# Sigmoid gates of an RWKV stage rewritten with exponential and logarithm on one table set

## The chip, the cores and the metric

The kernel runs on the 8 cores of one Trainium2 chip, in one launch. Each core works for itself: there is no exchange between cores. The metric is the device time of the slowest core, in microseconds. Three runs of the kernel before gave a median of 585.93 us.

## The reference, cut to what matters

The model has two layers. The first is causal attention (16 heads of 8) with a mixture of 64 experts; the change doesn't touch it. The second begins with four RWKV blocks over 2 sequences of 1024 tokens, 128 channels wide, and ends with a mixture of 8 experts. The change lies in the four blocks:

```python
for l in range(L):                      # L = 4
    h = layernorm(x, ln1_w[l], ln1_b[l]); hh = time_shift(h)
    ...                                 # xk, xv, xr mix h and hh
    k, v = xk @ Wk[l].T, xv @ Wv[l].T
    sr = sigmoid(xr @ Wr[l].T)
    rwkv = sr * wkv(time_decay[l], time_first[l], k, v)
    x = x + rwkv @ Wo[l].T
    h = layernorm(x, ln2_w[l], ln2_b[l]); hh = time_shift(h)
    kf = square(relu(xk @ Wck[l].T))    # 128 to 512 channels
    x = x + sigmoid(xr @ Wcr[l].T) * (kf @ Wcv[l].T)
```

`wkv` is a recurrence over the tokens; its output in each step is `(e1 * aa + e2 * v) / (e1 * bb + e2)`.

## The kernel before, in words

Cores 0 to 3 work on the first sequence and 4 to 7 on the second. Every core computes the RWKV blocks for all 1024 tokens of its sequence; only from the last block's end on does it keep to its own 256 tokens. `stage_rwkv` (L1240 on) is the last stage of the kernel. Activations stand with channels on the 128 partitions and tokens along the free side.

The stage works in units: u = 2 * layer + half, eight units of 512 tokens (HS), each in two chunks q = 0, 1 of 256 (CQ). A unit has a time part (norm, keys, values and receptance, the scans, the output product) and a channel part (norm, `up`, relu and square, `down`, gate). The engines' programs are written out by hand, one `body(u)` per engine, which interleaves the time part of unit u with the channel part of unit p = u - 1. In u = 1 to 6 both are there; these are called full units below. u = 0 stands apart ahead of the loop. In u = 7 there is only the time part; the last channel part (OWN_UNIT = 6) runs on a core's own 256 tokens in `last_experts`. Within one engine the order is fixed; between engines there are counting semaphores.

ScalarE's `body(u)` in order: the logarithms of the denominators (`log_den`, L1717), the square of the next norm's chunk 0 (`ln_square`, L98), the inverses (`inverse`, L1724: the exponential of minus the logarithm), the rest of the norms (L105 logarithm, L111 exponential), the copies of v, then `relu` and `square_relu` (L1731, L1737) of the channel part between the exponentials of the decays (`decay`, L1713). After relu(p,1,1) comes `time_sigmoid` (L1742) on both chunks at once, 128x512 from PSUM into `gates[:, 0:2]`; then relu(p,1,2); then `channel_sigmoid` (L1746) into `gates[:, 2:4]`; then relu(p,1,3) and the last square; and at the end a table load written by hand (`load_act_set`, L73), which brings back the set that holds exponential and logarithm. The load for the sigmoids is put in by the compiler ahead of the first Sigmoid; relu, square and copy need none. A relu's square follows one relu later: `square_relu` of n = 6 comes behind relu(1,3), and n = 7 behind that.

TensorE's `body(u)`: the norms' centre and variance products (L83, L90), `output` (L1499), `keys`, `values`, `receptance` (L1477 to L1493), `up` (L1512), `gate` (L1535, L1536) and `down` (L1519). A product of 256 columns in f32 runs as two passes in the records. The end of a body is down(0,0), up(1,2), up(1,3), down(0,1), down(1,0), down(0,2), down(1,1), down(0,3), down(1,2), down(1,3); each `down(q,j)` waits for the square of n = 4q + j. Behind it the next body begins with `time_centre(u + 1, 0)`, which needs the new residual of chunk 0. Where TensorE would have little to do, `keep_busy` issues filler products whose results nobody reads: 18 in u = 1 before the first variance, 50 in u = 7 before the output product.

VectorE's `fractions(u)` (L1956): n2 = e2 * v, the denominators den = bb + e2 in two chunks (L1961), num = n2 + aa, num times the time gates (L1967), and then `gated(u - 1, q)`: channel gate times the `down` product (L1988), added to the residual (L1990). `finish` (L1976) multiplies num by the inverse of the denominator at the start of the next body.

```python
def inverse(u, q):
    act.wait_ge(wkv_act, after_act(u, f"log_{q}"))
    act.activation(den..., den..., ACT.Exp, scale=-1.0, bias=den_bias[:, 0:1])
```

SyncE loads weights two layers ahead, and GpSimd multiplies them with the mixing vectors (L1420 to L1431). Neither is touched.

Of the kernel before, what the change touches and what calls it, by code (L numbers as in the profile page):

```python
# [6 lines left out]
ALU = mybir.AluOpType  # L7
# [26 lines left out]
EXP_LN_SET = 6  # L34
# [1201 lines left out]
TOP_EXPONENT, DEN_SHIFT = 25.0, 12.0  # L1236


def stage_rwkv(nc, G, A, out):
# [7 lines left out]
    DVE_STEPS = ("pp_0", "pp", "gap", "e2b", "e1b", "e2", "num", "aa", "bb", "n2", "den_0", "den_1",  # L1247
                 "num_n2", "num_gate", "rw_0", "rw_1")
    ACT_STEPS = ("e2b", "e1b", "e2", "log_0", "log_1", "inverse_0", "inverse_1")
# [7 lines left out]
    with ExitStack() as ctx:  # L1257
# [25 lines left out]
        own_nought, time_sig = mem.sem("rw_own_nought"), mem.sem("rw_time_sig")  # L1283
# [4 lines left out]
        cr_psum, sig_done = mem.sem("rw_cr"), mem.sem("rw_sig")  # L1288
# [82 lines left out]
        with nc.Block() as block:  # L1371
# [321 lines left out]
            def _(act):  # L1693
# [21 lines left out]
                def log_den(u, q):  # L1715
                    act.wait_ge(wkv_dve, after_dve(u, f"den_{q}"))
                    act.activation(den[:, chunk(q, CQ)], den[:, chunk(q, CQ)], ACT.Ln, scale=math.exp(-DEN_SHIFT))\  # L1717
                        .then_inc(wkv_act, 1)
# [20 lines left out]
                def time_sigmoid(u):  # L1739
                    act.wait_ge(r_psum, 2 * u + 2)  # L1740
                    at = 0 if u else 4
                    act.activation(gates[:, 0:2, :], banks[:, at:at + 2, 0:CQ], ACT.Sigmoid).then_inc(time_sig, 1)  # L1742

                def channel_sigmoid(u, n):
                    act.wait_ge(cr_psum, min(2 * u + 2, 2 * OWN_UNIT + 1))
                    act.activation(gates[:, 2:2 + n, :], banks[:, 2:2 + n, 0:CQ], ACT.Sigmoid).then_inc(sig_done, 1)  # L1746

                def last_experts():
                    log_den(UNITS - 1, 0)
                    log_den(UNITS - 1, 1)  # L1750
                    inverse(UNITS - 1, 0)
                    inverse(UNITS - 1, 1)
                    ln_square(act, G, ln_mid, 0, W)
                    ln_log(act, G, ln_mid, 0, W)
                    ln_exp(act, G, ln_mid, 0, W)
                    for j in range(4):
                        relu(OWN_UNIT, 0, j)
                    square_relu(OWN_UNIT, 3)
                    channel_sigmoid(OWN_UNIT, 1)
                    load_act_set(nc, act, EXP_LN_SET)  # L1760
                    ln_square(act, G, ln_own, 1, OWN)
                    ln_log(act, G, ln_own, 1, OWN)
                    ln_exp(act, G, ln_own, 1, OWN)
                    act.wait_ge(shifted, 1)
                    act.activation(logit[:, :, :], logit[:, :, :], ACT.Exp).then_inc(exp_done, 1)
                    for k in range(2):
                        act.wait_ge(gu_psum, 2 * k + 2)
                        act.copy(gate_s[:, k, :], g_bank[:, k, :]).then_inc(gu_kept, 1)
                    for k in range(2):
                        act.wait_ge(gu_psum, PAIRS + 2 * k + 2)  # L1770
                        act.copy(up_s[:, k, :], u_bank[:, k, :]).then_inc(gu_kept, 1)
                    act.wait_ge(chosen_turned, 1)
                    act.copy(chosen_t[:, :], logit_bank[:, :].bitcast(BF16)[0:3 * E, 0:OWN]).then_inc(chosen_kept, 1)
                    for k in range(2):
                        act.wait_ge(gu_scaled, k + 1)
                        act.activation(silu_s[:, k, :], gate_s[:, k, :], ACT.Silu).then_inc(silu_done, 1)
                    for t in range(TILES):
                        act.wait_ge(out_psum, t + 1)
                        act.copy(o_tok[:, t, :], out_bank[t][:, 0:P]).then_inc(o_kept, 1)

                def body(u):
# [34 lines left out]
                    time_sigmoid(u)  # L1816
                    if second:
                        relu(p, 1, 2)
                        channel_sigmoid(p, 2)
                        relu(p, 1, 3)  # L1820
                        square_relu(p, 7)
                    load_act_set(nc, act, EXP_LN_SET)
# [46 lines left out]
                time_sigmoid(0)  # L1869
                load_act_set(nc, act, EXP_LN_SET)  # L1870
# [5 lines left out]
            def _(dve):  # L1876
# [79 lines left out]
                def fractions(u):  # L1956
                    dve.wait_ge(wkv_act, after_act(u, "e2"))
                    dve.tensor_tensor(n2[:, :], e2[:, :], v_s[:, :], ALU.mult).then_inc(wkv_dve, 1)
                    dve.wait_ge(wkv_dve, after_dve(u, "bb"))
                    for q in range(2):  # L1960
                        dve.tensor_tensor(den[:, chunk(q, CQ)], bb[:, half(u)][:, chunk(q, CQ)], e2[:, chunk(q, CQ)], ALU.add)\  # L1961
                            .then_inc(wkv_dve, 1)
                    dve.wait_ge(wkv_dve, after_dve(u, "n2"))
                    dve.tensor_tensor(num[:, :], n2[:, :], aa[:, half(u)], ALU.add).then_inc(wkv_dve, 1)
                    dve.wait_ge(wkv_dve, after_dve(u, "num_n2"))
                    dve.wait_ge(time_sig, u + 1)
                    dve.tensor_tensor(num[:, :], num[:, :], gates[:, 0:2, :].rearrange("p q n -> p (q n)"), ALU.mult)\  # L1967
                        .then_inc(wkv_dve, 1)
# [4 lines left out]
                def finish(u, q):  # L1973
                    dve.wait_ge(wkv_dve, after_dve(u, "num_gate"))
# [8 lines left out]
                def gated(u, q):  # L1983
                    if u < 0:
                        return
                    dve.wait_ge(sig_done, u + 1)
# [53 lines left out]
                def last_experts():  # L2040
# [16 lines left out]
                    dve.wait_ge(sig_done, OWN_UNIT + 1)  # L2057
# [237 lines left out]
```

## Time and profile before

| | |
|---|---|
| runs of the kernel before | 585.93 us median of 3 (584.23 to 590.69) |
| the profiled execution's own time | 587.41 us |
| its span, slowest core (core 6) | 585.7 us |
| the other cores' spans | 571.7 to 583.6 us |
| TensorE, VectorE, ScalarE, GpSimd busy | 88%, 69%, 57%, 30% of the span |

The profile is of one execution, on the slowest core. Times in its rows are microseconds from the start of the span. A row's busy time is that of the engine's instructions, waits left out; matmuls overlap one another in the pipeline, so a run of passes steps on faster than one pass lasts. The chain of waits is followed back from the last instruction, at each step to what released it.

### The profile page before, as it was taken

How to read it: one execution, taken by the hardware profiler on the slowest of the kernel's cores; microseconds unless marked ns; L12 is line 12 of the kernel's file. 1: busy time of each engine (PE TensorE's matmuls, PEld its weight loads, DVE VectorE, ACT ScalarE, POOL GpSimd, SP SyncE). 2: the span in 40 equal slices, each digit the busy share in tenths (PEclk: the TensorE clock that was granted, in tenths of full speed). 3: DMA queues.
4: the chain of work that ended last, by engine and by line, in shares of the span. 5: the costliest groups of instructions: out<-in, count | busy, mean ns of one | idle time of the engine just before them, and what ended most of it. 6: DMA issues, size and time to landing. Idle time of an engine off the chain costs nothing. (4 is left out here: it accounts for less than half of the span.)

```text
span 585.7 us, 8077 instructions; the slowest of 8 cores (571.7 to 585.7 us)
## 1 busy us (share of the span) xinstructions
PE 518.3 (88%) x2638; PEld 344.5 (59%) x2638; DVE 404.7 (69%) x789; ACT 334.4 (57%) x630; POOL 177.7 (30%) x215
## 2 busy tenths in 40 slices
PE   7979999998989698874787999879999999998987
PEld 5744534433231476652566888648766766766976
DVE  2747899975643169763789777578877877877725
ACT  3302255663865676431654555557778878877453
POOL 5001103432560285422565666480301401000000
PEclk9857999996975989998799999989999999999999
DMA  4343360011201470189653410030001003000000
GB/s 117 103 126 83 78 149 12 11 36 41 63 8 58 98 190 1 20 163 256 235 160 103 130 55 1 25 111 1 0 7 54 1 4 92 0 1 1 2 1 9
DMA packets 27925, 38.15 MB, mean 65 GB/s; under 512 B 6466, under 2 KB 17840, under 8 KB 27440
## 3 DMA queue, kind: packets, MB, share of 16 engines
q1 hardware_dynamic: 26404, 35.99, 23.0%
q10 hardware_dynamic: 1480, 1.66, 1.1%
q8 instruction: 21, 0.34, 0.2%
q14 instruction: 20, 0.16, 0.1%
HBM read 33.85 MB, written 2.49 MB: 62 GB/s over the span
## 5 line engine op out<-in xcount | busy, mean ns | idle before, releaser
L929 ACT ACTIVATE pt<-psum 128x1024 f32<-128x1024 f32 (+3 forms) x96 | 75.8, 812 | 85.3 <-PE psum L788 84.4
L1041 DVE TENSOR_REDUCE part_max<-psum 128x1 f32<-128x512 f32 (+3 forms) x152 | 90.4, 654 | 22.4 <-PE psum L771 17.3
L863 PE MATMUL psum<-h_hi,moe_hi 128*128 128x512 f32 x132 | 55.4, 420 | 13.1 <-ACT va_g L988 13.1
L768 PE MATMUL psum<-ka,qa 72*128 72x512 bf16 (+3 forms) x192 | 60.0, 364 | 4.4 <-DMA ka<-rows_k 2.5
L988 ACT ACTIVATE va_g<-psum 128x512 f32<-128x512 f32 x66 | 39.3, 597 | 40.1 <-PE psum L865 35.2
L715 POOL TENSOR_SCALAR_AFFINE_SELECT pt<-pt 128x256 f32<-128x256 f32 x64 | 25.8, 406 | 116.5 <-ACT pt L929 116.3
L788 PE MATMUL psum<-qa,ka 75*128 75x512 bf16 (+3 forms) x192 | 52.4, 366 | 4.2 <-DMA qa<-neg_t 2.1
L127 PE MATMUL psum<-ident,centre 128*128 128x128 f32 x370 | 51.4, 299 | 4.8 <-DVE identb L295 4.0
L127 PEld LDWEIGHTS psum<-ident,centre 128*128 128x128 f32 x370 | 49.9, 214 | 7.3 <-issue 5.7
L864 PE MATMUL psum<-h_hi,moe_lo 128*128 128x512 f32 x132 | 53.3, 404 | 0.0
L865 PE MATMUL psum<-h_lo,moe_hi 128*128 128x512 f32 x132 | 52.5, 398 | 0.0
L805 PE MATMUL psum<-pt,va_g 128*32 128x512 f32 (+3 forms) x384 | 46.1, 554 | 0.5 <-POOL pt L715 0.3
L1170 DVE TENSOR_TENSOR va_g<-va_g,psum 128x512 f32<-128x512 f32 x27 | 18.4, 686 | 39.5 <-ACT va_g L988 34.2
L768 PEld LDWEIGHTS psum<-ka,qa 72*128 72x128 bf16 x192 | 19.4, 104 | 42.6 <-DVE part_max L1041 31.8
L724 POOL TENSOR_TENSOR moe_lo<-moe_raw,moe_hi 128x384 fp32r<-128x384 f32 x33 | 38.0, 1157 | 18.7 <-ACT moe_hi L1003 17.8
L863 PE MATMUL psum<-hid_parts,moe_hi 128*128 128x512 f32 x66 | 28.2, 427 | 16.8 <-DVE hid_parts L613 16.3
L863 PEld LDWEIGHTS psum<-h_hi,moe_hi 128*128 128x128 f32 x132 | 25.5, 193 | 21.7 <-issue 15.8
L1170 DVE TENSOR_TENSOR qa<-va_g,psum 128x512 f32<-128x512 f32 x39 | 26.7, 685 | 14.7 <-PE psum L865 8.8
L788 PEld LDWEIGHTS psum<-qa,ka 75*128 75x128 bf16 x192 | 16.6, 105 | 32.2 <-ACT pt L929 18.3
L613 POOL TENSOR_TENSOR hid_parts<-qa,hid_parts 128x512 fp32r<-128x512 f32 x20 | 26.0, 1301 | 30.0 <-ACT hid_parts L995 30.0
L90 PE MATMUL psum<-ln_sq,mean 128*128 128x256 f32 (+2 forms) x76 | 25.9, 429 | 8.2 <-ACT ln_sq L98 8.1
L1512 PE MATMUL psum<-mix_c,wt_c 128*128 128x256 f32 x104 | 29.5, 387 | 0.8 <-DVE mix_c L2055 0.6
(308 smaller groups left out, 1118.6 us busy)
## 6 DMA issues: line engine op xcount, KB each, us to landing
qa<-comb_rows SPq DMA_DIRECT2D x32, 256.0 KB, 6.5
ka<-comb_rows SPq DMA_DIRECT2D x32, 256.0 KB, 4.2
moe_raw<-in_moe_w SPq DMA_DIRECT2D x33, 192.0 KB, 3.5
wt_c<-in_channel_w SPq DMA_DIRECT2D x4, 512.0 KB, 3.6
qa<-rows_q SPq DMA_DIRECT2D x9, 192.0 KB
ka<-rows_k SPq DMA_DIRECT2D x9, 192.0 KB
part_od<-acc SPq DMA_DIRECT2D x16, 64.0 KB, 2.1
wmod<-in_L_wmod ACTq DMA_DIRECT2D x2, 384.0 KB, 7.5
```

Of the source, the lines that this page charges most:

```text
L127: pe.matmul(bank[:, 0:P], G.centre[:, :], G.ident[:, :], start=True, stop=True)
L724: pool.tensor_tensor(w_lo[s % RING][:, :, :], raw[s % RAWS][:, :, :], w_hi[s % RING][:, :, :].bitcast(F32), ALU.subtract).then_inc(w_split, 1)
L768: mm = pe.matmul(bank[:, nk * h:nk * (h + 1)], qa[0:ROWS, g, h0 + h, chunk(i, P)], ka[0:ROWS, g, h0 + h, k0:k0 + nk], start=True, stop=Tru ...
L788: mm = pe.matmul(score_bank[u % 2][:, k, 0:n], ka[0:ROWS + 3, g, 2 * p + k, chunk(j, P)], qa[0:ROWS + 3, g, 2 * p + k, q0:q0 + n], start=T ...
L805: mm = pe.matmul(acc_bank[32 * h:32 * h + 32, q0 - CH * c:CH], va_g[g % 2][:, j, h, :], pt[:, 2 * (q % 2) + h // 2, h % 2, 0:n], start=(j ...
L863: pe.matmul(bank[:, :], w_hi[k][:, what, :], hi, start=start, stop=False, skip_group_check=True)
L864: pe.matmul(bank[:, :], w_lo[k][:, what, :], hi, start=False, stop=False, skip_group_check=True)
L865: return pe.matmul(bank[:, :], w_hi[k][:, what, :], lo, start=False, stop=stop, skip_group_check=True)
L929: act.activation(pt[:, u % 4, :, 0:n], score_bank[u % 2][:, :, 0:n], ACT.Exp, scale=SCALE)\
L988: act.activation(sg[n % 2], gate_bank[n % 2][:, :], ACT.Silu).then_inc(silu_done, 1)
L1041: dve.tensor_reduce(part_max[:, h0:h0 + heads, slot], bank_of("fill", f)[:, 0:heads * nk].rearrange("p (h n) -> p h n", h=heads), AX_X, AL ...
L1170: dve.tensor_tensor(gu[n % GUS], sg[n % 2], up_bank[n % 2][:, :], ALU.mult).then_inc(gu_done, 1)
```

## The change

The sigmoids of the stage are no longer computed with the Sigmoid function. The receptance r is cut off at -30 first, as relu(r + 30), and then exp(-relu(r + 30) + 30) = exp(-max(r, -30)). In the time part 1 plus this exponential is multiplied into the denominator (`den_fall`), before the denominator's logarithm and its negative exponential, so that the inverse holds the gate as well, and the multiply of num by the gates falls away. `n2` moves behind the two fused operations. In the channel part the gate is exp(-ln(1 + exp(-max(r, -30)))): four activations in a row, where each waits for the one before it. The two table loads of a unit, the one ahead of the first Sigmoid and the one written by hand at the end, go; in the last channel gate (256 columns) likewise. The semaphores `time_sig` and `sig_done` are replaced by steps of `wkv_act` and by `cr_exp`.

```diff
+LOW_RECEPTANCE = -30.0
...
-    DVE_STEPS = ("pp_0", "pp", "gap", "e2b", "e1b", "e2", "num", "aa", "bb", "n2", "den_0", "den_1",
-                 "num_n2", "num_gate", "rw_0", "rw_1")
-    ACT_STEPS = ("e2b", "e1b", "e2", "log_0", "log_1", "inverse_0", "inverse_1")
+    DVE_STEPS = ("pp_0", "pp", "gap", "e2b", "e1b", "e2", "num", "aa", "bb", "den_0", "den_1",
+                 "den_fall_0", "den_fall_1", "n2", "num_n2", "rw_0", "rw_1")
+    ACT_STEPS = ("e2b", "e1b", "e2", "kept", "fall", "log_0", "log_1", "inverse_0", "inverse_1")
...
                 def log_den(u, q):
-                    act.wait_ge(wkv_dve, after_dve(u, f"den_{q}"))
+                    act.wait_ge(wkv_dve, after_dve(u, f"den_fall_{q}"))
...
-                def time_sigmoid(u):
+                def time_fall(u):
                     act.wait_ge(r_psum, 2 * u + 2)
                     at = 0 if u else 4
-                    act.activation(gates[:, 0:2, :], banks[:, at:at + 2, 0:CQ], ACT.Sigmoid).then_inc(time_sig, 1)
-
-                def channel_sigmoid(u, n):
+                    act.activation(gates[:, 0:2, :], banks[:, at:at + 2, 0:CQ], ACT.Relu, bias=-LOW_RECEPTANCE).then_inc(wkv_act, 1)
+                    act.wait_ge(wkv_act, after_act(u, "kept"))
+                    act.activation(gates[:, 0:2, :], gates[:, 0:2, :], ACT.Exp, scale=-1.0, bias=-LOW_RECEPTANCE).then_inc(wkv_act, 1)
+
+                def channel_gates(u, n):
                     act.wait_ge(cr_psum, min(2 * u + 2, 2 * OWN_UNIT + 1))
-                    act.activation(gates[:, 2:2 + n, :], banks[:, 2:2 + n, 0:CQ], ACT.Sigmoid).then_inc(sig_done, 1)
+                    now = gates[:, 2:2 + n, :]
+                    act.activation(now, banks[:, 2:2 + n, 0:CQ], ACT.Relu, bias=-LOW_RECEPTANCE).then_inc(cr_exp, 1)
+                    act.wait_ge(cr_exp, 4 * u + 1)
+                    act.activation(now, now, ACT.Exp, scale=-1.0, bias=-LOW_RECEPTANCE).then_inc(cr_exp, 1)
+                    act.wait_ge(cr_exp, 4 * u + 2)
+                    act.activation(now, now, ACT.Ln, bias=1.0).then_inc(cr_exp, 1)
+                    act.wait_ge(cr_exp, 4 * u + 3)
+                    act.activation(now, now, ACT.Exp, scale=-1.0).then_inc(cr_exp, 1)
...
                     square_relu(OWN_UNIT, 3)
-                    channel_sigmoid(OWN_UNIT, 1)
-                    load_act_set(nc, act, EXP_LN_SET)
+                    channel_gates(OWN_UNIT, 1)
                     ln_square(act, G, ln_own, 1, OWN)
...
-                    time_sigmoid(u)
+                    time_fall(u)
                     if second:
                         relu(p, 1, 2)
-                        channel_sigmoid(p, 2)
+                        channel_gates(p, 2)
                         relu(p, 1, 3)
                         square_relu(p, 7)
-                    load_act_set(nc, act, EXP_LN_SET)
...
                 decay(0, "e2", e2, 1.0)
-                time_sigmoid(0)
-                load_act_set(nc, act, EXP_LN_SET)
+                time_fall(0)
...
                 def fractions(u):
                     dve.wait_ge(wkv_act, after_act(u, "e2"))
-                    dve.tensor_tensor(n2[:, :], e2[:, :], v_s[:, :], ALU.mult).then_inc(wkv_dve, 1)
                     dve.wait_ge(wkv_dve, after_dve(u, "bb"))
                     for q in range(2):
                         dve.tensor_tensor(den[:, chunk(q, CQ)], bb[:, half(u)][:, chunk(q, CQ)], e2[:, chunk(q, CQ)], ALU.add)                            .then_inc(wkv_dve, 1)
+                    dve.wait_ge(wkv_act, after_act(u, "fall"))
+                    for q in range(2):
+                        dve.wait_ge(wkv_dve, after_dve(u, f"den_{q}"))
+                        dve.scalar_tensor_tensor(den[:, chunk(q, CQ)], gates[:, q, :], 1.0, den[:, chunk(q, CQ)], ALU.add, ALU.mult)                            .then_inc(wkv_dve, 1)
+                    dve.tensor_tensor(n2[:, :], e2[:, :], v_s[:, :], ALU.mult).then_inc(wkv_dve, 1)
                     dve.wait_ge(wkv_dve, after_dve(u, "n2"))
                     dve.tensor_tensor(num[:, :], n2[:, :], aa[:, half(u)], ALU.add).then_inc(wkv_dve, 1)
-                    dve.wait_ge(wkv_dve, after_dve(u, "num_n2"))
-                    dve.wait_ge(time_sig, u + 1)
-                    dve.tensor_tensor(num[:, :], num[:, :], gates[:, 0:2, :].rearrange("p q n -> p (q n)"), ALU.mult)\
-                        .then_inc(wkv_dve, 1)
...
                 def finish(u, q):
-                    dve.wait_ge(wkv_dve, after_dve(u, "num_gate"))
+                    dve.wait_ge(wkv_dve, after_dve(u, "num_n2"))
...
                 def gated(u, q):
-                    dve.wait_ge(sig_done, u + 1)
+                    dve.wait_ge(cr_exp, 4 * u + 4)
```

## Rows read from the trace of the kernel before

**Rows 1.** Windows of one full unit: engines' busy us, granted clock, DMA share, GB/s
```profile
...
442.50:464.00 21.50, 20.20 (x86) 15.05 (x85) 16.80 (x35) 17.26 (x42) 4.40 (x4) 1.00 0.12 37
```

**Rows 2.** Chain of waits in order of time: start us, us, what
```profile
...
421.07 1.28 ACT L1742
...
441.37 0.45 PE psum L1512 x2
442.54 1.28 ACT L1742
...
446.40 1.28 ACT L73
...
448.74 0.70 PE psum L90 x2
```

**Rows 3.** Timeline, ScalarE: start us, us, line, operation, out<-in [idle before <-releaser]
```profile
...
443.84 0.60 ACT L1742 ACTIVATE gates<-psum 128x512 f32<-128x512 f32 x1
444.33 0.38 ACT L1731 ACTIVATE relu<-psum 128x256 f32<-128x256 f32 x1
...
445.38 0.40 ACT L1731 ACTIVATE relu<-psum 128x256 f32<-128x256 f32 x1
445.64 0.74 ACT L1737 ACTIVATE kf<-relu 128x256 f32<-128x256 f32 x2
...
448.32 0.36 ACT L98 ACTIVATE ln_sq<-psum 128x256 f32<-128x256 f32 x1
```

**Rows 4.** Groups by line and form, ScalarE: xcount | busy us, mean ns | idle before us
```profile
...
L111 ACT ACTIVATE ln_rs<-ln_rs 128x256 f32<-128x256 f32 x28 | 11.6, 414 | 0.7
...
L1724 ACT ACTIVATE den<-den,den_bias 128x256 f32<-128x256 f32 x16 | 7.2, 496 | 0.0
L1717 ACT ACTIVATE den<-den 128x256 f32<-128x256 f32 x16 | 5.8, 409 | 1.1 <-DVE den L1961 1.0
...
L1713 ACT ACTIVATE e2b<-e2b 128x512 f32<-128x512 f32 x7 | 4.4, 629 | 0.4 <-DVE e2b L1932 0.4
```

**Rows 5.** Timeline, VectorE, of the same unit
```profile
...
443.03 0.84 DVE L1961 TENSOR_TENSOR den<-bb,e 128x256 f32<-128x256 f32 x2
...
446.30 0.42 DVE L1988 TENSOR_TENSOR kvs<-gates,psum 128x256 f32<-128x256 f32 x1 [1.05 <-PE psum L1519]
```

**Rows 6.** Timeline, TensorE, of the same unit
```profile
...
443.80 3.46 PE L1519 MATMUL psum<-kf,wt_c 128*128 128x256 f32 x14
447.24 0.70 PE L83 MATMUL psum<-r,centre 128*128 128x256 f32 x2
```

**Rows 7.** Timeline, unit 0: the filler multiplications and the last product
```profile
...
401.95 4.18 PE L127 MATMUL psum<-ident,centre 128*128 128x128 f32 x36
...
404.80 0.83 DVE L1976 TENSOR_TENSOR rw<-num,den 128x256 f32<-128x256 f32 x2
```

**Rows 8.** Timeline, unit 7: the filler multiplications and the last own product
```profile
...
543.33 11.33 PE L127 MATMUL psum<-ident,centre 128*128 128x128 f32 x100
...
551.59 0.46 DVE L2038 COPY_PREDICATED rw_own<-own,rw 128x257 f32<-128x257 int32 x1
```

**Rows 9.** Timeline, last channel gate: load, product, the next norm's square
```profile
...
564.21 1.28 ACT L1746 ACT_TABLE_LOAD   x1
...
565.92 0.42 DVE L2059 TENSOR_TENSOR kvs<-gates,psum 128x256 f32<-128x256 f32 x1 [5.32 <-ACT gates L1746]
...
568.12 0.38 ACT L98 ACTIVATE ln_sq<-psum 128x256 f32<-128x256 f32 x1 [0.92 <-PE psum L83]
```

**Rows 10.** Timeline, TensorE, at the entry of the recurrent stage
```profile
...
390.76 0.77 PE L1477 MATMUL psum<-hp_time,wt_a 128*128 128x256 f32 x2 [1.97 <-DVE h L2152]
```

**Rows 11.** Windows of 2 us behind that pause, TensorE: busy us, granted clock, DMA share
```profile
...
392.00:394.00 2.00, 2.00 (x6) 0.50 0.35 98
```

**Rows 12.** Chain of waits, one pair of passes behind that pause
```profile
...
391.53 0.85 PE psum L1478 x2
```

**Rows 13.** Waits of the six full units: who <- whom: us in total, times, longest
```profile
...
PEld psum L1519 <- ACT kf L1737: 3.3, 12, 0.3
```

More of the change, by code:

```diff
@@ L1282, in stage_rwkv @@
         den_bias = m.sb("den_bias", [P, 1])
-        own_nought, time_sig = mem.sem("rw_own_nought"), mem.sem("rw_time_sig")
+        own_nought = mem.sem("rw_own_nought")
         k_psum, v_psum, r_psum = mem.sem("rw_k"), mem.sem("rw_v"), mem.sem("rw_r")
@@ L1287, in stage_rwkv @@
         o_psum, r_mid = mem.sem("rw_o"), mem.sem("rw_r_mid")
-        cr_psum, sig_done = mem.sem("rw_cr"), mem.sem("rw_sig")
+        cr_psum, cr_exp = mem.sem("rw_cr"), mem.sem("rw_cr_exp")
         f_psum, relu_done, kf_done = mem.sem("rw_f"), mem.sem("rw_relu"), mem.sem("rw_kf")
@@ L1957, in fractions @@
                     dve.wait_ge(wkv_act, after_act(u, "e2"))
-                    dve.tensor_tensor(n2[:, :], e2[:, :], v_s[:, :], ALU.mult).then_inc(wkv_dve, 1)
                     dve.wait_ge(wkv_dve, after_dve(u, "bb"))
                     for q in range(2):
-                        dve.tensor_tensor(den[:, chunk(q, CQ)], bb[:, half(u)][:, chunk(q, CQ)], e2[:, chunk(q, CQ)], ALU.add)\
-                            .then_inc(wkv_dve, 1)
+                        dve.tensor_tensor(den[:, chunk(q, CQ)], bb[:, half(u)][:, chunk(q, CQ)], e2[:, chunk(q, CQ)], ALU.add)                            .then_inc(wkv_dve, 1)
+                    dve.wait_ge(wkv_act, after_act(u, "fall"))
[3 more added lines that the diff above has]
+                    dve.tensor_tensor(n2[:, :], e2[:, :], v_s[:, :], ALU.mult).then_inc(wkv_dve, 1)
                     dve.wait_ge(wkv_dve, after_dve(u, "n2"))
                     dve.tensor_tensor(num[:, :], n2[:, :], aa[:, half(u)], ALU.add).then_inc(wkv_dve, 1)
-                    dve.wait_ge(wkv_dve, after_dve(u, "num_n2"))
-                    dve.wait_ge(time_sig, u + 1)
-                    dve.tensor_tensor(num[:, :], num[:, :], gates[:, 0:2, :].rearrange("p q n -> p (q n)"), ALU.mult)\
-                        .then_inc(wkv_dve, 1)
                     if 0 <= u - 1 < OWN_UNIT:
@@ L2056, in last_experts @@
                                              ALU.mult, ALU.add).then_inc(mixed_k, 1)
-                    dve.wait_ge(sig_done, OWN_UNIT + 1)
+                    dve.wait_ge(cr_exp, 4 * OWN_UNIT + 4)
                     dve.wait_ge(kv_psum, 2 * OWN_UNIT + 1)
```

## The prediction

> **What bounds the kernel now.** I read the cores first (core 6 is the slowest, a span of 585.7 us in an execution of 587.41; the other 1.7 us lie outside it), then the recurrent stage by windows, then the chain of waits, then one unit of the stage on each engine. The stage is the last of the kernel. In a unit of it TensorE is 20.20 us busy of 21.50, at the full clock, ScalarE 17.26, VectorE 16.80 [rows 1]. But a busy share doesn't say what ends last, and the chain of waits does: in each of the six full units (u = 1 to 6; u = 0 and u = 7 have no channel part) it leaves TensorE at 441.8, runs through ScalarE alone until 448.7 (relu, square, the sigmoid tables' load, gates, relu, gates, relu, squares, the load back, logarithms, the norm's square) and goes back to TensorE with the norm's variance at 448.74 [rows 2]. Both loads stand in it, six times each. The first load of a unit starts at 421.07 in u = 1 and at 442.54 in u = 2, one period, 21.47 us, apart, and the other units repeat it. So ScalarE's order between the squares and the norm sets the period, and there the change works.
>
> **What goes.** Per full unit: two loads of 1.28 us [rows 2] and, on VectorE, the multiply of num by gates. The sigmoid pair of 512 columns stays in length, as a Relu: `gates` took 0.60 and the next relu begins 0.11 before its end (443.84 + 0.60 against 444.33) [rows 3].
>
> **What comes.** ScalarE: time part Relu 512, Exp 512; channel part Relu, Exp, Ln, Exp, all 512, each but the first waiting for the one before it. Exp 512 from SBUF is 0.63 (`e2b`); Ln 512 from SBUF has no row: Ln 256 from SBUF is 0.409, and 256 more elements cost Exp 0.215 (0.629 against 0.414), so 0.62; bounds 0.41 (as if the width were free) and 0.82 (two of the 256 ones) [rows 4]. A dependent pair loses the 0.1 us of overlap and pays the semaphore: before 28 exponentials (L111), each behind its own logarithm, ScalarE was idle 0.7 us in all, 0.03 us each. VectorE: two fused operations of 256 columns, for which the plain additions of the same size are the nearest row, 0.84 a pair [rows 5]; I take 0.96, as a fused one reads a third operand.
>
> **One unit, step by step [rows 2, 3, 6].** The square before the first load ends as that starts, 442.54, in both kernels.
> - Time part: Relu 442.42 to 443.02, Exp 443.05 to 443.68. Relu(1,2) starts at 443.58 instead of 444.33: 0.75 us earlier; its square ends at 444.26. That gains nothing on TensorE, whose passes of `down` (fourteen recorded, in 3.46 us) run on from 443.80, 0.22 us each, and reach `down(1,1)`, which needs this square, with the seventh, at 445.1 [rows 6].
> - Channel part: Relu 444.15 to 444.75, Exp to 445.41, Ln to 446.07, Exp to 446.72. Relu(1,3) starts at 446.62 instead of 445.38, and the square of n = 6 at 446.88 instead of 445.64, for 0.43 us: it ends at 447.32, 1.24 us later.
> - TensorE has done `down(0,3)` by 446.1 and now stands still until 447.37, some 1.25 us, where it had 0.3. Then come four passes and the norm's centre behind them. Two passes take 0.70 behind a wait (447.24), 0.11 more than in a run, where a pair steps on by 0.43 and drains in 0.16: 0.54 + 0.43 to 448.34, the centre 0.59 to 448.93. It ended at 447.94 before [rows 6].
> - ScalarE, with no load back, does its two logarithms 447.5 to 448.2, 0.2 us earlier than before, and then waits. The norm's square starts at 448.97 instead of 448.32 [rows 3]. Everything behind it in program order (the inverses, the norm's logarithm, the variance on TensorE) goes with it.
> So the gain of the load back is spent and the bound moves: before, the norm's square waited for ScalarE itself and the centre was early by 0.38 us; now it waits for TensorE, which waits for the late square. The price is 448.97 - 448.32 = 0.65 us for each full unit.
>
> **What lies beside it.** VectorE: the denominators, 443.03 to 443.87 behind n2 before, stand ahead of it now; the fused pair follows the exponential of 443.68 and ends near 444.7, n2 and num_n2 near 446.1; the gate product waited until 446.30 before and can start when the last Exp is done, 446.79, so its sum ends at 447.67, before the centre's turn at 448.34 [rows 5]. The second product comes with `down(1,3)` at 448.6, its sum at 449.5, 0.4 us before the second centre asks. The logarithms of 447.5 need the fused pair of 444.7. In u = 0 the filler multiplications (36 passes until 406.13) cover all: the time part is done near 401.4, the denominators are as before behind the entry of two chunks, and `rw`, done at 405.63 before, is some 0.4 us later, while TensorE asks for it only behind the filler [rows 7]. If that cover were gone, u = 0 would cost those 0.4 us. In u = 7 the filler of 100 passes ends at 554.66 and the last `rw_own` at 552.05; the fused pair and the order of n2 add about 0.3 us, inside the 2.6 us of cover [rows 8]. Nothing for both. Last gate (256 columns): the load of 564.21 and the Sigmoid let VectorE go on at 565.92; Relu 0.38 from 564.10, Exp, Ln and Exp 0.41 each with 0.03 between let it go on at 565.83: 0.1 us earlier, and VectorE stood waiting for just that. The load back behind it would end at 567.2, and ScalarE waited for the next norm until 568.12: nothing [rows 9]. DMAs, GpSimd's weight products and their queues are neither moved nor passed.
>
> **Sum.** 6 x 0.65 - 0.1 = +3.8 us: 587.41 + 3.8 = 591.2 for an execution like the profiled one. This one lies 1.5 us above the median of the runs shown, 585.93, so I take 589.7 for the time. Its own range: Ln between its bounds (-0.2, +0.2) and 0.1 us for the spacing of the steps give 0.35 to 0.95 for a unit, so +2.0 to +5.6: 587.9 to 591.5.
>
> **Where a cost has no row: the constants.** The new Relu and Exp have a constant bias of 30, the Ln one of 1. An exponential of 256 columns takes 0.496 with a bias read from a tile (`den_bias`) and 0.414 without: 0.08 us [rows 4]. Whether a constant other than nought is such an operand or lies in the instruction, no row shows: bounds 0 and 0.08 each. I take 0, because a bias that isn't given is a constant too, and costs nothing in these rows. The Trainium skill ("ScalarE: Activation LUTs", What ACT_TABLE_LOAD costs) puts an operand from a tile at about 93 ns, and gives none of that to a constant in the instruction; by it the sum is the same with 0, and 5 x 0.093 = 0.47 us more for each full unit with an operand.
>
> **Rivals.**
> - *The constants are fetched.* Five instructions of a full unit pay 0.08: +0.41, all on the chain, and the last gate +0.24. 6 x 1.06 + 0.15 = +6.5: 592.4. For it: eps and den_bias are tiles, though constants. Against it: the biasless rows.
> - *TensorE's clock falls in the new pause.* Before the stage's first keys TensorE paused 1.97 us, and then ran at the half level, 1.2 GHz (0.50 between 392 and 394) [rows 10, 11]. The new pause is 1.25 us and a second of about 0.5 follows it. A pair of passes takes 0.85 us there [rows 12] and 0.43 at full clock, so three pairs ahead of the norm's square cost 1.3 us. In three to six units: +7.7 to +11.6, 593.6 to 597.5. Against it: the stretch ahead of the pause is full, and none of a unit's pauses so far, the longest 0.80 us from 447.94 to 448.74, lets it fall [rows 1, 2, 6]. The Trainium skill ("TensorE: Matmul & The Clock Gate", What's actually happening) says that the clock follows how busy the engine has been recently, which is the same threat.
> - *Not slower.* The late square is absorbed: if TensorE and VectorE had the room, the period would follow ScalarE's own sum, which goes from 442.53 to 447.69 (5.16 us) down to 442.53 to 447.51 (4.98 us). It decides if the centre is ready when the logarithms end, at 448.2, that is if `down(1,2)` starts by 446.6, not 447.37. Then 6 x -0.18 - 0.1 = -1.2: 584.7. For it: two engines' slack is judged from one unit, and ScalarE's idle is nil in that stretch. Against it: TensorE already waits for squares twice in every full unit, 3.3 us in twelve times [rows 13].
> - That the loads don't go can't be excluded by a row, but every other function of the stage runs behind the set loaded at L73 without a load of its own.
>
> **Chances.** Forecast 0.60; constants fetched 0.13; clock 0.10; not slower 0.12; anything else 0.05. This kernel's measurement tells about 1% from no change, 5.9 us. Beyond that on the slow side lie 0.08 of the forecast's 0.60 (terms and run-to-run spread), 0.09 of the constants' 0.13, all 0.10 of the clock and 0.03 of the rest: 0.30. Faster by it: 0.02 of "not slower" and 0.02 of the rest, 0.04. Within 1%: 0.66. Range 585.0 to 595.0: it takes in nearly all of the forecast and the constants, half of the third rival and the cheaper half of the clock's.
>
> **What would show it.** Right: no load between 400 and 570; per full unit the square of n = 6 1.2 us later after the first relu of the part; TensorE idle 1.2 us ahead of that `down`, the norm's square waiting for the centre, a period of 22.1 us; VectorE's last gate product 0.1 us earlier. Wrong: the new Relu or Exp longer than 0.60 and 0.63 (constants); a granted clock below 1.00 between 410 and 535; a period of 21.3 us; or VectorE as what the logarithms wait for.

## The result, and the profile after

| | before | after |
|---|---|---|
| median of 8 runs each, us | 587.07 (584.23 to 590.69) | 588.89 (588.24 to 592.23) |
| ratio of the times | | 1.0047, 95% interval 1.0024 to 1.0069 |
| profiled execution, us | 587.41 | 591.07 |
| its span, slowest core | 585.7 (core 6) | 589.3 (core 4) |
| from the stage's first filler product to the end of the span, us | 186.3 on every core | 190.1 to 190.2 on every core |
| period of a full unit, us | 21.47 | 22.12 |

The kernel became 0.47% slower, 2.8 us by that ratio, and the interval (1.4 to 4.1 us) excludes no change. It is below the 1% that the prediction took as its bound. Here and below, medians and ratios leave out executions in which one die's cores ran at a lower granted clock than the other's. The last two rows measure the mechanism far better. Ahead of the stage the cores differ, by up to 22 us in one execution, and from run to run; from the first of unit 0's filler multiplications on, all eight cores need the same time to 0.1 us. I call that the stretch, and read it from one line's instructions and the core's span, for before:

```profile
core 6 of [0, 1, 2, 3, 4, 5, 6, 7], span 585.7 us
...
L127 PE MATMUL psum<-ident,centre x52: 271/275/275, 399.4 to 405.9; 128*128 128x128 f32 x52
```

and for after:

```profile
core 4 of [0, 1, 2, 3, 4, 5, 6, 7], span 589.3 us
...
L127 PE MATMUL psum<-ident,centre x52: 271/275/275, 399.2 to 405.6; 128*128 128x128 f32 x52
```

585.7 - 399.4 = 186.3 and 589.3 - 399.2 = 190.1. Over all cores, with two decimals, the difference is 3.85 us (186.26 to 186.34 against 190.11 to 190.19). The forecast was 3.8. All experiments below are read in this number.

A full unit by windows (columns as in [rows 1]). TensorE's busy time and the granted clock stand nearly as before; the length differs:

```profile
442.90:465.02 22.12, 19.91 (x85) 15.20 (x85) 17.02 (x36) 17.07 (x45) 4.23 (x4) 1.00 0.12 36
```

The chain of waits, the part that answers to [rows 2]. Where it stayed on ScalarE from the first load to the norm, it now leaves ScalarE for TensorE at 447.80, through four passes of `down` and the centre, and comes back for the norm's square only at 449.40:

```profile
444.70 0.49 ACT gates L1750
...
445.22 0.64 ACT gates L1752
...
445.88 0.64 ACT gates L1754
...
447.08 0.36 ACT relu L1732
447.44 0.31 ACT kf L1738
...
447.80 1.13 PE psum L1520 x4
448.93 0.45 PE psum L83 x2
...
449.40 0.39 ACT ln_sq L98
```

ScalarE's timeline of the same unit (against [rows 3]): no load, six gate instructions, and 0.74 us of idle ahead of the norm's square, where it had none.

```profile
442.56 0.41 ACT L1738 ACTIVATE kf<-relu 128x256 f32<-128x256 f32 x1
442.87 0.59 ACT L1743 ACTIVATE gates<-psum 128x512 f32<-128x512 f32 x1
443.49 0.63 ACT L1745 ACTIVATE gates<-gates 128x512 f32<-128x512 f32 x1
...
446.54 0.63 ACT L1756 ACTIVATE gates<-gates 128x512 f32<-128x512 f32 x1
...
447.34 0.71 ACT L1738 ACTIVATE kf<-relu 128x256 f32<-128x256 f32 x2
447.95 0.71 ACT L1718 ACTIVATE den<-den 128x256 f32<-128x256 f32 x2
449.40 0.38 ACT L98 ACTIVATE ln_sq<-psum 128x256 f32<-128x256 f32 x1 [0.74 <-PE psum L83]
```

TensorE (against [rows 6]). The fourteen passes of `down` are split; between the parts it stands for 1.23 us, waiting for the square:

```profile
444.24 2.32 PE L1520 MATMUL psum<-kf,wt_c 128*128 128x256 f32 x10
447.80 1.13 PE L1520 MATMUL psum<-kf,wt_c 128*128 128x256 f32 x4 [1.23 <-ACT kf L1738]
448.77 0.59 PE L83 MATMUL psum<-r,centre 128*128 128x256 f32 x2
```

VectorE (against [rows 5]): the fused pair, and the product that waits for the last exponential and not for `down`:

```profile
444.15 0.76 DVE L1971 SCALAR_TENSOR_TENSOR den<-gates,den 128x256 f32<-128x256 f32 x2 [0.31 <-ACT gates L1745]
...
447.20 0.42 DVE L1994 TENSOR_TENSOR kvs<-gates,psum 128x256 f32<-128x256 f32 x1 [0.86 <-ACT gates L1756]
```

The sizes of the new instructions by form (L1754 is the Ln, L1750 the Relu), and the waits of the six full units. The 1.23 us stands six times, 7.4 us in all:

```profile
L1754 ACT ACTIVATE gates<-gates 128x512 f32<-128x512 f32 x6 | 3.8, 630 | 0.2
...
L1750 ACT ACTIVATE gates<-psum 128x512 f32<-128x512 f32 x6 | 3.5, 588 | 0.0
```

```profile
PE psum L1520 <- ACT kf L1738: 7.4, 6, 1.2
```

Unit 0's last product (against [rows 7]), and unit 7's filler and last own product (against [rows 8]):

```profile
404.63 0.76 DVE L1982 TENSOR_TENSOR rw<-num,den 128x256 f32<-128x256 f32 x2
...
547.05 11.33 PE L127 MATMUL psum<-ident,centre 128*128 128x128 f32 x100
...
555.37 0.45 DVE L2044 COPY_PREDICATED rw_own<-own,rw 128x257 f32<-128x257 int32 x1
```

The last channel gate (against [rows 9]): VectorE waits 5.25 us where it waited 5.32.

```profile
569.56 0.42 DVE L2065 TENSOR_TENSOR kvs<-gates,psum 128x256 f32<-128x256 f32 x1 [5.25 <-ACT gates L1756]
```

### The profile page after: what moved, and what is told of

It reads as the page before. It is cut to its first block and busy times, and to the rows that moved or that the text cites. A ratio compares the mean times of both kernels' runs of the same rounds, so it can differ in the third digit from the quotient of the medians.

```text
span 589.3 us, 8103 instructions; the slowest of 8 cores (567.6 to 589.3 us)
## 1 busy us (share of the span) xinstructions
PE 511.4 (87%) x2638; PEld 343.7 (58%) x2638; DVE 406.0 (69%) x797; ACT 328.1 (56%) x641; POOL 177.7 (30%) x215
## 5 line engine op out<-in xcount | busy, mean ns | idle before, releaser
L127 PE MATMUL psum<-ident,centre 128*128 128x128 f32 x370 | 49.0, 290 | 6.3 <-DVE identb L295 4.0
L788 PE MATMUL psum<-qa,ka 75*128 75x512 bf16 (+3 forms) x192 | 50.3, 351 | 4.1 <-DMA qa<-neg_t 2.0
L127 PEld LDWEIGHTS psum<-ident,centre 128*128 128x128 f32 x370 | 47.7, 205 | 8.6 <-issue 7.1
L805 PE MATMUL psum<-pt,va_g 128*32 128x512 f32 (+3 forms) x384 | 44.3, 537 | 0.5 <-POOL pt L715 0.3
L1520 PE MATMUL psum<-kf,wt_c 128*128 128x256 f32 x104 | 26.2, 385 | 7.4 <-ACT kf L1738 7.4
L1003 ACT CAST moe_hi<-moe_raw 128x384 fp32r<-128x384 f32 x21 | 10.8, 514 | 38.9 <-DMA moe_raw<-in_moe_w 23.7
```

The costliest lines, as they stand in the source:

```text
L127: pe.matmul(bank[:, 0:P], G.centre[:, :], G.ident[:, :], start=True, stop=True)
L788: mm = pe.matmul(score_bank[u % 2][:, k, 0:n], ka[0:ROWS + 3, g, 2 * p + k, chunk(j, P)], qa[0:ROWS + 3, g, 2 * p + k, q0:q0 + n], start=T ...
L805: mm = pe.matmul(acc_bank[32 * h:32 * h + 32, q0 - CH * c:CH], va_g[g % 2][:, j, h, :], pt[:, 2 * (q % 2) + h // 2, h % 2, 0:n], start=(j ...
```

## The experiments

My theory: the period is set by the time at which ScalarE releases the square of n = 6, so each dependent gate instruction ahead of it costs its own length, 0.66 us, in each of six units, and nothing else of the change counts. The rivals: VectorE's longer path to the logarithms; the constants; ScalarE's load in general, wherever the instructions stand; and the clock. Each run's stretch, over its cores:

| run | stretch, us | against after | profiled execution, us |
|---|---|---|---|
| before | 186.3 | -3.85 | 587.41 |
| after | 190.15 | | 591.07 |
| n2_first | 190.10 to 190.16 (one core 190.28) | 0.0 | 593.3 |
| const_tiles | 193.13 to 193.20 | +3.0 | 595.05 |
| three | 186.01 to 186.20 | -4.1 | 590.43 |
| five | 198.49 to 199.99 | +8.3 to +9.8 | 600.01 |
| five_filled | 194.53 to 194.69 | +4.45 | 591.25 |
| squares_first | 194.85 to 200.6 | +4.7 to +10.5 | 597.6 |
| squares_filled | 192.25 to 192.38 | +2.15 | 596.13 |
| time_alone | 190.27 to 190.42 | +0.15 | 594.38 |
| relu_gates | 183.63 to 183.74 | -6.5 | 583.98 |
| cut_on_vector | 185.19 to 185.34 (cores 0 and 1: 185.9) | -4.9 | 589.17 |

The last column shows why single times don't do here: against after, n2_first and three take longer and five_filled shorter than their stretches say, by what the slowest core spent ahead of the stage.

**VectorE's order.** n2 goes back ahead of the denominators, all else as after:

```diff
+                    dve.tensor_tensor(n2[:, :], e2[:, :], v_s[:, :], ALU.mult).then_inc(wkv_dve, 1)
                     dve.wait_ge(wkv_dve, after_dve(u, "bb"))
...
-                    dve.tensor_tensor(n2[:, :], e2[:, :], v_s[:, :], ALU.mult).then_inc(wkv_dve, 1)
```

> VectorE's n2 goes back ahead of the denominators, all else as in the changed kernel. Measure: the stretch from the first filler product of u = 0 to the end of the span, 190.15 us in the changed kernel and 186.3 in the one before, on every core. Theory (the price sits in ScalarE's channel chain and the late square of n = 6; VectorE has slack): 190.15 +- 0.1, the period stays 22.12 us. Rival (VectorE's new order or its wait for the exponential costs part of the 3.85 us): the stretch moves by 0.3 us or more.

Measured 190.10 to 190.16 on seven cores and 190.28 on one, no difference. The norm's square waited 0.74 us for the centre as in after:

```profile
437.78 0.74 DVE L1972 SCALAR_TENSOR_TENSOR den<-gates,den 128x256 f32<-128x256 f32 x2
442.93 0.38 ACT L98 ACTIVATE ln_sq<-psum 128x256 f32<-128x256 f32 x1 [0.74 <-PE psum L83]
```

By itself this is a light test. The fused pair had 0.31 us of wait in hand, and against the norm's square it ends only 0.08 us later than in after (442.93 - 438.52 = 4.41 against 449.40 - 444.91 = 4.49). That VectorE's path to the logarithms is off the bound follows more strongly from after's own rows: the pair is done at 444.91, and the logarithms start at 447.95, right behind the square. cut_on_vector below puts 0.69 us more on VectorE ahead of the denominators and still becomes shorter.

**The constants.** 30 and 1 read from tiles of one column (the exponentials with the constant 30 likewise):

```diff
-ACT.Relu, bias=-LOW_RECEPTANCE)
+ACT.Relu, bias=cut[:, 0:1])
...
-ACT.Ln, bias=1.0)
+ACT.Ln, bias=one[:, 0:1])
```

> The constants 30 and 1 are read from tiles of one column, as den_bias is. Theory (in the changed kernel they lie in the instruction and cost nothing): five activations of a full unit take 0.08 to 0.09 us more, all on the chain, the last gate three: 190.15 + 6 x 0.42 + 0.25 = 192.9 us. Rival (they are fetched already): 190.15 us, durations unchanged.

Measured 193.13 to 193.20. By form:

```profile
L1753 ACT ACTIVATE gates<-psum,cut 128x512 f32<-128x512 f32 x6 | 4.1, 677 | 0.0
```

677 ns against 588 with the constant in the instruction, and 722 against 630 for Exp and Ln: 0.09 us for each operand from a tile. Five in a unit and three in the last gate make 6 x 0.46 + 0.27 = 3.0 us, all of it on the chain. So in the change the constants cost nothing, and the rival that had them fetched is out. The Trainium skill ("ScalarE: Activation LUTs", What ACT_TABLE_LOAD costs) says 93 ns for such an operand; the trace agrees with 0.089 and 0.092.

This run also bears on the clock. TensorE's pause grew to 1.70 us in each of the six full units, on all eight cores, and the granted clock stayed at 1.00 in the stage:

```profile
446.54 1.13 PE L1521 MATMUL psum<-kf,wt_c 128*128 128x256 f32 x4 [1.70 <-ACT kf L1739]
412.00:540.00 128.00, 112.45 (x477) 86.07 (x475) 96.72 (x198) 100.77 (x248) 15.76 (x16) 1.00 0.07 18
```

**One step fewer, one more.** three leaves the cut out and takes the exponential of a quarter of the receptance, so its channel gates are not the sigmoids of the model; five puts another Relu behind the last exponential:

```diff
-                    act.activation(now, banks[:, 2:2 + n, 0:CQ], ACT.Relu, bias=-LOW_RECEPTANCE).then_inc(cr_exp, 1)
-                    act.wait_ge(cr_exp, 4 * u + 1)
-                    act.activation(now, now, ACT.Exp, scale=-1.0, bias=-LOW_RECEPTANCE).then_inc(cr_exp, 1)
+                    act.activation(now, banks[:, 2:2 + n, 0:CQ], ACT.Exp, scale=-0.25).then_inc(cr_exp, 1)
```

```diff
                     act.activation(now, now, ACT.Exp, scale=-1.0).then_inc(cr_exp, 1)
+                    act.wait_ge(cr_exp, 5 * u + 4)
+                    act.activation(now, now, ACT.Relu).then_inc(cr_exp, 1)
```

> From the changed kernel: the channel's first activation, the cut at -30, is left out and the exponential takes a quarter of the receptance, which keeps it in range; so the channel gates are those of another scale. Theory: 0.62 us off the chain, TensorE's pause 0.6 us, the norm's square where it was in the kernel before (448.33 against 448.32 in its unit): 190.15 - 3.8 - 0.1 = 186.25 us. Rival (something else, VectorE or the time part, stands close behind): less than 2 us gained.

> From the changed kernel: a fifth dependent activation of 512 columns (Relu of the finished gate, which leaves it as it is) in the channel chain, ahead of relu(p,1,3). Theory: the chain is on the path with its whole length, 0.62 + 0.03 us more for each full unit and 0.4 for the last gate: 190.15 + 3.9 + 0.4 = 194.5 us, with TensorE's pause 1.9 us instead of 1.23, where the clock holds as it does in the changed kernel. Rival (the pause alone decides the clock, and it falls at 1.9 us as it did at 1.6 us with the squares first): about 1.3 us more for each unit in which it falls, up to 202 us.

three measured 186.01 to 186.20: 4.1 us less, 0.66 for each full unit. That is a dependent exponential (0.63) with its 0.03 us of semaphore, as the one that now reads PSUM takes only the Relu's 0.59. TensorE's pause shrank from 1.23 to 0.57 us:

```profile
449.94 1.13 PE L1520 MATMUL psum<-kf,wt_c 128*128 128x256 f32 x4 [0.57 <-ACT kf L1738]
```

five measured 198.5 on two cores and 199.8 to 200.0 on the others, more than the instruction. Core 5 has two units side by side that last 22.8 and 24.1 us, from the first exponential of one to that of the next. Windows over them (the second stops 0.4 us short of its unit's end) and TensorE's timeline with the longer pause:

```profile
444.50:467.30 22.80, 19.91 (x86) 15.19 (x85) 17.19 (x36) 17.76 (x45) 4.61 (x5) 1.00 0.11 35
467.30:491.00 23.70, 20.77 (x84) 15.71 (x83) 16.64 (x35) 17.40 (x44) 3.17 (x5) 0.93 0.02 4
472.00:475.00 3.00, 2.53 (x6) 1.54 (x6) 1.66 (x4) 1.18 (x3) 0.00 (x0) 0.50 0.00 0
```

```profile
471.05 1.37 PE L1520 MATMUL psum<-kf,wt_c 128*128 128x256 f32 x4 [1.91 <-ACT kf L1738]
```

Both units have a pause of 1.91 us. In the first the clock stays at 1.00; in the second it falls to 0.50, 1.2 GHz, while the products behind the pause run, and the unit takes 1.3 us more. Each core had three or four such units of six, all with the same pause of 1.9 us. The clean units fit the theory: 22.80 - 22.12 = 0.68.

**The same with TensorE kept busy.** Six filler multiplications between `down(0,3)` and `down(1,2)`, which touch nothing that is read:

```diff
                         down(p, 0, 3)
+                        keep_busy(pe, G, banks[:, 0, 384:512], 6)
                         down(p, 1, 2)
```

> The kernel with five activations in the channel chain, with six filler products of 128 columns (some 1.3 us) between down(0,3) and down(1,2), into a part of a PSUM bank that nobody reads; they fit in the pause of 1.9 us. Theory (what the five-activation kernel took beyond 194.5 us, 3.9 to 5.4 us, is TensorE's half clock): the clock stays at 1.00 in the stage and the stretch is 190.15 + 6 x 0.69 + 0.4 = 194.7 us on every core. Rival (the extra time comes from the longer chain by another way, contention or a wait that the clock only accompanies): it stays at 198 to 200 us.

```profile
412.00:540.00 128.00, 118.76 (x542) 93.80 (x540) 95.10 (x194) 101.47 (x252) 16.38 (x16) 1.00 0.07 18
```

```profile
442.76 1.50 PE L127 MATMUL psum<-ident,centre 128*128 128x128 f32 x12
444.83 1.13 PE L1520 MATMUL psum<-kf,wt_c 128*128 128x256 f32 x4 [0.57 <-ACT kf L1739]
```

Measured 194.53 to 194.69 on all eight cores, with the clock at 1.00 throughout. So the excess of five was the clock: 3.9 us for three falls and 5.3 for four, 1.3 each. And the fifth step costs 4.45 us, 6 x 0.67 and 0.43 in the last gate.

**The squares ahead of the gates.** `relu(p, 1, 3)` and `square_relu(p, 7)` go ahead of `channel_gates(p, 2)`: then the square is early and the gates are what comes late.

```diff
                         relu(p, 1, 2)
-                        channel_gates(p, 2)
                         relu(p, 1, 3)
                         square_relu(p, 7)
+                        channel_gates(p, 2)
```

> relu(p,1,3) and the squares of n = 6 and 7 go ahead of the channel part's four activations. Theory: TensorE's pause of 1.23 us ahead of down(1,2) is gone, but the gate comes some 0.9 us later, VectorE's product and sum with it, and the centre waits for the residual instead: the norm's square 1.0 us later than in the kernel before instead of 0.65, the stretch 190.15 + 6 x 0.37 = 192.4 us. Rival (the late square is all that costs, the gate has slack): the price goes with it, 186.3 us or less.

Measured 194.85 (core 7) to 200.6 (cores 0 to 2). The expectation had left out the clock. Core 7 has two clean periods of 22.48 us, then two of 23.7 and a clean one again. TensorE's timeline behind the pause, and the same two units by windows:

```profile
464.91 0.70 PE L83 MATMUL psum<-r,centre 128*128 128x256 f32 x2 [1.59 <-DVE r L1996]
...
467.25 1.06 PE L1500 MATMUL psum<-rw,wt_a 128*128 128x256 f32 x2
```

```profile
439.50:462.00 22.50, 19.93 (x86) 15.21 (x85) 17.11 (x36) 17.11 (x44) 5.42 (x6) 1.00 0.11 36
462.00:485.70 23.70, 21.13 (x86) 16.34 (x85) 16.87 (x36) 17.14 (x43) 2.77 (x3) 0.93 0.02 4
```

The pair at 464.91 lasts 0.70, as at full clock, and the one at 467.25 takes 1.06. So the order as such costs 0.36 us a unit (the whole gate chain, the product and the sum then stand between ScalarE and the centre), and the falls come on top. The length of the pause alone does not decide about the clock: here it fell in two to six units of each core with pauses of 1.59 to 1.61 us, and in const_tiles it never fell with 1.70. What differs is where the pause stands. Here two passes separate it from the next one, of 0.47 us; in const_tiles six passes do. Whether that is the reason, no run isolates. With five fillers behind `down(p, 1, 3)`:

```diff
                         down(p, 1, 3)
+                        keep_busy(pe, G, banks[:, 0, 384:512], 5)
```

> The kernel with relu(p,1,3) and its squares first, with five filler products (1.1 us) between down(1,3) and the next centre, in the pause of 1.6 us. Theory: the clock stays at 1.00 in the stage and the stretch is what the moved bound alone makes, 190.15 + 6 x 0.36 = 192.3 us on every core, instead of 194.9 to 200.6. Rival as for the other filled kernel: no change, or more, if the fillers delay the centre.

Measured 192.25 to 192.38, the clock at 1.00 in the stage on all cores: 6 x 0.36, as expected. The order of the change, gates ahead of the last squares, is the better one of the two.

**The time part alone.** The channel gate is a Sigmoid again with its load, and a load back follows the squares:

```diff
-                    now = gates[:, 2:2 + n, :]
...
+                    act.activation(gates[:, 2:2 + n, :], banks[:, 2:2 + n, 0:CQ], ACT.Sigmoid).then_inc(cr_exp, 1)
...
                         square_relu(p, 7)
+                        load_act_set(nc, act, EXP_LN_SET)
```

> From the changed kernel: the channel gate is one Sigmoid again, with the load ahead of it and the load back; only the time part is by exponential and denominator. Stretch from the first filler product of u = 0 to the end: 186.3 before, 190.15 changed. Theory: both loads stand behind the time part now, ScalarE's own order is the bound again, the norm's square waits for ScalarE and not for TensorE, 0.69 us later than before: 186.3 + 6 x 0.69 = 190.4 us. So the time part's form alone costs what the whole change costs. Rival (the channel part alone makes the price, the time part saves its 0.65 us against a load): 186.3 - 3.9 = 182.4 us.

```profile
447.45 0.41 ACT L1738 ACTIVATE kf<-relu 128x256 f32<-128x256 f32 x1
447.88 1.28 ACT L1749 ACT_TABLE_LOAD   x1
449.17 0.60 ACT L1749 ACTIVATE gates<-psum 128x512 f32<-128x512 f32 x1
...
452.60 0.36 ACT L98 ACTIVATE ln_sq<-psum 128x256 f32<-128x256 f32 x1
```

Measured 190.27 to 190.42. Half of the change costs as much as all of it, 0.15 us more, for another reason: both loads stay in the chain, the norm's square waits for nobody (no idle on its row), and ScalarE's own sum has one exponential more than before. The channel part's form alone, with the Sigmoid kept in the time part, was not run. The Trainium skill ("ScalarE: Activation LUTs", What ACT_TABLE_LOAD costs) puts a switch of tables at about 2.66 us with the draining of the engine. In this kernel the measurement decides otherwise: the load lasts 1.28 us, begins 0.02 us behind the instruction ahead of it and ends 0.01 us before the one behind.

**What could the loads give at most?** The kernel before with Relu for both Sigmoids, and no loads:

```diff
-banks[:, at:at + 2, 0:CQ], ACT.Sigmoid).then_inc(time_sig, 1)
+banks[:, at:at + 2, 0:CQ], ACT.Relu).then_inc(time_sig, 1)
...
-                    load_act_set(nc, act, EXP_LN_SET)
```

> From the kernel before: both Sigmoids are replaced by Relu and the loads of the stage are gone, so the gates aren't computed; it shows what the thirteen loads and their returns (20 loads, 25.7 us of ScalarE) are worth at most. Theory: ScalarE's work between the squares and the norm was the bound by only 0.4 us; behind it stand down(0,3), the gate's product and sum, and the centre. The norm's square 0.42 us earlier in each full unit, the last gate 0.2: 186.3 - 2.7 = 183.6 us. Rival (the loads are worth their length, 2.57 us in each full unit and more at the end): 186.3 - 15.4 - 1.3 = 169.6 us.

(By form the stretch of the kernel before has 18 loads for the gates, nine at L73, eight at L1742 and one at L1746; the count in the expectation is too high. One more, for the Silu of the last experts, stands in every kernel.) Measured 183.63 to 183.74: 23.1 us of loads, 18 x 1.28, are worth 2.65 us.

```profile
445.02 0.42 DVE L1985 TENSOR_TENSOR kvs<-gates,psum 128x256 f32<-128x256 f32 x1 [0.97 <-PE psum L1519]
...
446.69 0.38 ACT L98 ACTIVATE ln_sq<-psum 128x256 f32<-128x256 f32 x1 [1.67 <-PE psum L83]
```

ScalarE is idle for 1.67 us in each unit: `down`, the product, the sum and the centre set the period now, 21.07 us. As the product waits for `down` and not for the gate, faster gates would give no more, as long as the rest keeps its order: a rewriting of the gates alone has 2.65 us, 0.45%, to gain here.

**A version that keeps the result and beats the change.** VectorE cuts the channel receptance at -30, and ScalarE's order becomes Exp, relu(1,3), Ln, square n = 6, Exp, square n = 7. One dependent step less, and the square ahead of the last exponential:

```diff
+                    dve.tensor_scalar(gates[:, 2:2 + n, :], banks[:, 2:2 + n, 0:CQ], LOW_RECEPTANCE, None, ALU.max).then_inc(cr_cut, 1)
...
-                        channel_gates(p, 2)
-                        relu(p, 1, 3)
-                        square_relu(p, 7)
+                        channel_exp(p, 2)
+                        relu_alone(p, 1, 3)
+                        channel_log(p, 2)
+                        square_relu(p, 6)
+                        channel_inverse(p, 2)
+                        square_relu(p, 7)
```

> From the changed kernel: VectorE cuts the channel receptance at -30 as it takes it from PSUM, right behind the scans; ScalarE does exponential, relu(p,1,3), logarithm, square 6, exponential, square 7. The result is the same. Theory: the square of n = 6 ends at 445.9 in the unit of the prediction, TensorE's pause is gone, the residual with the gate becomes the last to come, the norm's square 0.16 us earlier than in the kernel before: 186.3 - 6 x 0.16 - 0.15 = 185.2 us, 0.2% faster than before and 0.8% faster than the changed kernel. Rival (VectorE's 0.7 us more ahead of the denominators is on the path): 186.3 us or more.

Measured 185.19 to 185.34 on six cores and 185.9 on cores 0 and 1. The period is 21.26 to 21.28 us on all eight; behind the blocks, over the last 10 us of their spans, cores 0 and 1 had a granted clock of 0.82 where the others had 1.00. The time is 586.61 us, median of 11 runs, beside 588.18 for 14 of the kernel before in the same comparison: ratio 0.9975, interval 0.9947 to 1.0004. So against the kernel before the gain of 1.1 us shows in the stretch and isn't settled in the time; against the change it is 4.9 us in the stretch.

```profile
444.91 0.42 DVE L2015 TENSOR_TENSOR kvs<-gates,psum 128x256 f32<-128x256 f32 x1 [0.26 <-ACT gates L1768]
...
446.58 0.38 ACT L98 ACTIVATE ln_sq<-psum 128x256 f32<-128x256 f32 x1 [0.79 <-PE psum L83]
```

## Why the prediction was right, and where it was off

- **Which wait replaces the loads.** Predicted: the square of n = 6 comes 1.24 us later, TensorE stands 1.25 us, and the norm's square waits for the centre, 0.65 us late in each full unit. The trace has 1.23 us, six times, and a period of 22.12 against 21.47. three and five_filled show that it is this and not only agrees: one step fewer or more moves the stretch by 4.1 and 4.45 us.
- **The sum.** +3.8 predicted, +3.85 measured in the stretch; 591.2 for an execution like the profiled one, 591.07 measured; 589.7 against a median of 588.89. The price is +1.8 by the medians of 8 and +2.8 by the ratio, whose interval, 1.4 to 4.1 us, holds both the forecast and the stretch's 3.85. That the profiled execution agrees to 0.1 us is luck: the executions of the kernel after range over 4 us (588.24 to 592.23), by what happens ahead of the stage.
- **The unknown prices.** Ln of 512 columns: 0.62 taken, 0.63 measured. The constants: 0 taken and 0 measured; const_tiles shows the other end, 0.09 where 0.08 was the bound. Relu 512: 0.60 taken, 0.59 measured.
- **The fused pair** is a term that I mis-sized: 0.96 us taken for the third operand, 0.76 measured, less than the 0.84 of the plain additions [rows 5], which took 0.76 too in the trace after. Nothing waited for it: the pair was done 3.0 us before the logarithms.
- **The covered ends.** `rw` of unit 0 should have come 0.4 us later and didn't: it is done at 405.39, where it was done at 405.63, and the stretch begins 0.2 us earlier. In unit 7 I expected 0.3 us of the 2.6 us of cover to go; 2.56 are left (558.38 - 555.82). As both were covered, neither miss shows in the time. The last gate gave 0.07 us back for 0.1.
- **The rival "not slower"** needed `down(1,2)` by 446.6, 4.06 us behind the end of the square that the first load followed (442.54). After has that end at 442.97 and the `down` at 447.80, 4.83 us behind it, as the forecast had (447.37). cut_on_vector shows an order in which the period does fall below the one of before.
- **The rival of the clock** didn't come true. Its price was right: 1.3 us for a fall, as five and squares_first have it. Its condition, the length of the pause, is only part of it: 1.23 us (after) and 1.70 us (const_tiles) left the clock alone in every unit, 1.9 us (five) lowered it in three or four units of six, and 1.6 us at another place (squares_first) in two to six. My expectation for squares_first forgot the clock though the prediction had named it.

## What to carry to other kernels

Before you take instructions off an engine, look for what the engine releases behind them: here 23 us of table loads were worth 2.65 us, and the four dependent instructions that replaced them held back one square that TensorE needed. A chain of dependent steps can be opened: put what others wait for between its steps, and give a step to an engine with room. When TensorE's pause grows, price the clock beside the pause, and try a few filler multiplications in it.

## What the runs showed of the hardware

- TensorE's granted clock stayed at 2.4 GHz with a longest pause in each unit of 1.23 us (after) and of 1.70 us (const_tiles), on all cores. With 1.91 us at the same place (five), and with 1.59 to 1.61 us behind the last `down` (squares_first), it fell to 1.2 GHz in some units and not in others of the same core. A full unit with a fall took 1.25 to 1.3 us more. With five or six filler multiplications in the pause it stayed at 1.00 on all cores.
- A fused scalar_tensor_tensor pair of 256 columns took 0.76 us on VectorE (after), as a pair of plain additions did in the same trace.
- A load of ScalarE's tables took 1.28 us and had 0.01 to 0.02 us of idle around it (time_alone). An operand from a tile cost an activation 0.09 us, a constant in the instruction nothing (const_tiles).
- A dependent activation of 512 columns cost 0.66 us of a chain (three, five_filled).
